# A macaron layer on one core: the first group's stacks made by TensorE, and both score pairs of an attention set issued side by side

### What is the reference?

```python
def _L0_attn_ref(x, W1, b1, Wp, bp):
    B, S, E = x.shape                      # 4, 1024, 256
    H, d = 16, 16
    h = jnp.swapaxes((x @ W1 + b1).reshape(B, S, H, 3 * d), 1, 2)
    q, k, v = (h[..., :d], h[..., d:2 * d], h[..., 2 * d:])
    w = jnp.einsum('bhqd,bhkd->bhqk', q, k) / d ** 0.5
    mask = jnp.tril(jnp.ones((S, S)))
    w = jax.nn.softmax(w * mask - (1.0 - mask) * 1e6, axis=-1)
    a = jnp.einsum('bhqk,bhkd->bhqd', w, v)
    return jnp.swapaxes(a, 1, 2).reshape(B, S, E) @ Wp + bp

# _L0_ffn_ref: 8 experts; each takes the 256 tokens of a batch with its largest gate
# probability, gelu(xin @ w1) @ w2, times the probability, added back into its rows
x = x + 0.5 * _L0_ffn_ref(_layernorm(x), gate_w, w1, w2)
x = x + _L0_attn_ref(_layernorm(x), W1, b1, Wp, bp)
x = x + 0.5 * _L0_ffn_ref(_layernorm(x), gate_w, w1, w2)
```

### What does the change do?

The first group of the first batch no longer goes through DRAM. VectorE builds four 128x128 matrices of zeros and ones (`pick`) out of the identity, in a part of `rT_hi` that is free at that time. TensorE multiplies them with the high and low parts of queries and keys, which puts every row at its place in the stacks, in four steps (half x stack) of four matmuls with 512 columns; ScalarE copies each step's 1024 columns from `bankB` to `sq` or `sk` (with a bias of one for `sk`, for the row of ones). The order in `HEAD` changes: the clearing stands behind the transposed rows instead of ahead of them and leaves slot 0 out on GpSimd, the first sixteen maxima follow the stacks at once, the second group's queries and keys come behind them, and the values stand between the second group of maxima (one after every eight). Second part: in every set of every group, the order `scores 0, maxima, scores 1, weigh, maxima` becomes `maxima, scores 0, scores 1, maxima, weigh`, and with an odd number of maxima the larger part now comes first.

```diff
--- before.py
+++ after.py
@@ -1443,19 +1443,18 @@
 
         for i in range(N):
             share = SHARES[i] if ahead and i < len(SHARES) else []
-            cut = len(share) // 2
-            yield "scores", g, i, 0
+            cut = (len(share) + 1) // 2
             for m in share[:cut]:
                 yield ("max", g + 1) + m
+            yield "scores", g, i, 0
             yield "scores", g, i, 1
+            for m in share[cut:]:
+                yield ("max", g + 1) + m
             yield from weighed(g, i - LAG, first)
             if i == LAG - 1 and not first:
                 yield "sums", g - 1, 1
             if i == HT - 1 + LAG:
                 yield "sums", g, 0
-            for m in share[cut:]:
-                yield ("max", g + 1) + m
-
             if i == LAG and not first:
                 yield "out", g - 1, 1
             if i == HT + LAG:
@@ -1500,9 +1499,13 @@
             (3, 7): VALUES[0:1], (3, 9): VALUES[1:2], (3, 11): VALUES[2:3], (4, 1): VALUES[3:]}
     TAIL = {(4, 4): ATT, (4, 5): PROJ[:2], (4, 6): PROJ[2:] + [("send",)], (4, 7): [("gate_stats",)],
             (4, 8): [("rows",)], (4, 9): ROW, (4, 11): [("gate",)]}
-    HEAD = Segment([("clear",)] + X + [("ready",), ("qk", 4, 0), ("qk", 4, 1), ("spill", 4)]
-                   + [("stack", 4)] + VALUES + [("qk", 5, 0), ("qk", 5, 1), ("spill", 5)]
-                   + [("max", 4) + m for m in EARLY] + [("top", 4, 0), ("stack", 5)] + [("max", 4) + m for m in LATE] + [("top", 4, 1)]
+    STACK = [("pick", half, which) for half in range(2) for which in range(2)]
+    LATER = [("max", 4) + m for m in LATE]
+    PART = len(LATER) // PAIRS // 2 * 2
+    HEAD = Segment(X + [("ready",), ("clear",), ("qk", 4, 0), ("qk", 4, 1)] + STACK
+                   + [("max", 4) + m for m in EARLY] + [("qk", 5, 0), ("qk", 5, 1), ("spill", 5), ("top", 4, 0), ("stack", 5)]
+                   + [step for n in range(PAIRS) for step in LATER[PART * n:PART * (n + 1)] + VALUES[n:n + 1]]
+                   + LATER[PART * PAIRS:] + [("top", 4, 1)]
                    + list(once(group(4, first=True), {})))
     LOOP = Segment(once([s for g in (1, 2, 3, 4) for s in group(g)], {**RESIDUAL, **NEXT, **TAIL}), HEAD)
     SEARCH = {(2, 4): [("open",)], **{(2 + (5 + n) // N, (5 + n) % N): [("count", n)] for n in range(DIGITS)}}
@@ -1529,6 +1532,8 @@
         qk_hi, qk_lo = (sb(n, [P, T], F32R) for n in ("qk_hi", "qk_lo"))
         sq, sk = (sb(n, [P, NS, 2, T], F32R) for n in ("sq", "sk"))
         val = sb("val", [P, TT, NH * VW + 16], F32)
+        pick = rT_hi[:, 0, :].rearrange("k (n p m) -> k n p m", n=4, p=2)
+        ones_row = sb("ones_row", [P, 1], F32)
         ex = sb("expo", [P, NX, G, BANK], F32)
         oT = sb("oT", [P, T], F32)
         first_top = sb("first_top", [P, G, HT], F32)
@@ -1541,7 +1546,7 @@
 
         A_filled, B_filled = sem("A_filled"), sem("B_filled")
         ringA, ringB, ringO = Ring(sem("A_free"), 3), Ring(sem("B_free"), 2), Ring(sem("O_free"), 1)
-        filled, padded = sem("filled"), sem("padded")
+        filled, padded, chosen, picked = sem("filled"), sem("padded"), sem("chosen"), sem("picked")
         x_loaded, an_ready, w_ready = en.x_loaded, en.an_ready, en.w_ready
         res_loaded, hi_ready = sem("res_loaded"), sem("hi_ready")
         stacked = [sem(f"stacked{k}") for k in range(2)]
@@ -1566,7 +1571,7 @@
 
         def turn_of(g, b):
 
-            return (HG // 2) * b + g // 2 + 1
+            return (HG // 2) * b + g // 2 + g % 2
 
         def tops_of(g, half, b):
 
@@ -1584,7 +1589,7 @@
 
         def score_bank(g, b, i, p):
 
-            return 2 * (N * nth(g, b) + i) + p
+            return len(STACK) + 2 * (N * nth(g, b) + i) + p
 
         def heads(x):
 
@@ -1618,9 +1623,9 @@
                                          part[first:first + G * D, :].bitcast(F32)).then_inc(spilled, 16)
                     elif kind == "stack":
                         g, k = a[0], slot(a[0], b)
-                        if seg is HEAD and g == 4:
+                        if seg is HEAD:
                             sp.wait_ge(filled, 2)
-                        sp.wait_ge(spilled, SPILLING * (nth(g, b) + 1))
+                        sp.wait_ge(spilled, SPILLING * nth(g, b))
                         sp.sem_inc(sp_steps, 1)
                         for x in range(2):
                             for row, stack, rows, n in ((0, sq, q_rows, 2 * D), (2 * D, sq, q_rows, D), (0, sk, k_rows, D), (D, sk, k_rows, 2 * D)):
@@ -1662,8 +1667,8 @@
                     if kind == "stats":
                         gate_rstd(m1, pool, b + 1, c.power)
                     elif kind == "clear":
-                        pool.memset(sk[:].bitcast(F32), 1.0).then_inc(filled, 1)
-                        pool.memset(sq[:].bitcast(F32), 0.0).then_inc(filled, 1)
+                        pool.memset(sk[:, 1:].bitcast(F32), 1.0).then_inc(filled, 1)
+                        pool.memset(sq[:, 1:].bitcast(F32), 0.0).then_inc(filled, 1)
                         last_adds(pool)
                     elif kind == "gather":
                         pool.wait_ge(g_.table_out, 16 * (B // 2 + 1))
@@ -1736,6 +1741,18 @@
                             last = split3(bankA[:, k, :], (wqk_hi[:, ch, g % HG, :], wqk_lo[:, ch, g % HG, :]),
                                           (xT_hi[:, ch, cut], xT_lo[:, ch, cut]), ch, ch == KC - 1)
                         last.then_inc(A_filled, 1)
+                    elif kind == "pick":
+
+                        half, which = a
+                        n = STACK.index(step)
+                        pe.wait_ge(chosen, 1)
+                        A.wait_emptied(pe, ("qk", 4, half))
+                        ringB.wait_free(pe, n)
+                        cut = slice(half * HALF, (half + 1) * HALF)
+                        for p in range(2):
+                            pe.matmul(bankB[:, n % 2, p, :], pick[:, 2 * which, p, :], qk_hi[:, cut], start=True, stop=False)
+                            last = pe.matmul(bankB[:, n % 2, p, :], pick[:, 2 * which + 1, p, :], qk_lo[:, cut], start=False, stop=True)
+                        last.then_inc(B_filled, 1)
                     elif kind == "v":
                         k = A.fill(pe, step)
                         for n in range(2):
@@ -1750,8 +1767,10 @@
                         last.then_inc(A_filled, 1)
                     elif kind == "max":
                         g, h, qt, k0, k1 = a
-                        if a[1:] == EARLY[0]:
+                        if a[1:] == EARLY[0] and nth(g, b):
                             pe.wait_ge(stacked[g % 2], STACKING * turn_of(g, b))
+                        elif a[1:] == EARLY[0]:
+                            pe.wait_ge(picked, len(STACK))
                         k = A.fill(pe, step)
                         rows, _ = heads(h // 2)
                         pe.matmul(bankA[:, k, 0:k1 - k0], sq[rows, slot(g, b), h % 2, qt * P:(qt + 1) * P],
@@ -1780,7 +1799,7 @@
                         half, kt = SETS[i]
                         ringB.wait_emptied(pe, score_bank(g, b, i, 1))
                         if i == 0:
-                            pe.wait_ge(padded, 1)
+                            pe.wait_ge(padded, 2)
                         if crosses(i):
                             pe.wait_ge(masked, DIAG * nth(g, b) + crosses(i))
                         if kt == 0:
@@ -1835,10 +1854,25 @@
                     elif kind == "qk":
                         g, half = a
                         k = A.take(act, step)
-                        if half == 0 and not (seg is HEAD and g == 4):
-                            act.wait_ge(spilled, SPILLING * nth(g, b))
+                        if half == 0 and seg is HEAD and g == 5:
+                            act.wait_ge(B_filled, len(STACK))
+                        elif half == 0 and seg is not HEAD:
+                            act.wait_ge(spilled, SPILLING * (nth(g, b) - 1))
                         act.activation(qk_hi[:, half * HALF:(half + 1) * HALF], bankA[:, k, :], ACT.Identity,
                                        bias=bqk[:, g % HG:g % HG + 1]).then_inc(hi_ready, 1)
+                    elif kind == "pick":
+                        half, which = a
+                        n = STACK.index(step)
+                        act.wait_ge(B_filled, n + 1)
+                        to = (sq, sk)[which][:, 0, :, half * HALF:(half + 1) * HALF]
+                        if which:
+                            last = act.activation(to, bankB[:, n % 2, :, :], ACT.Identity, bias=ones_row[:])
+                        else:
+                            last = act.activation(to, bankB[:, n % 2, :, :], ACT.Copy)
+                        ringB.emptied(last)
+                        if step == STACK[-1]:
+                            ringB.wait_emptied(act, n)
+                            act.sem_inc(picked, len(STACK))
                     elif kind == "scores":
                         g, i, p = a
```

(9 more changed lines are left out.)

### Where does the old version spend its time?

How to read it: one execution, slowest core, us unless ns; L and a number is a source line. 1 busy time by engine, 2 the same in 40 slices (tenths; PEclk the granted TensorE clock), 3 DMA queues, 4 the chain that set the end, 5 groups by cost and what they waited for, 6 DMA issues and landing times. The chain is left out here.

```text
span 1709.3 us, 29446 instructions
## 1 busy us (share of the span) xinstructions
PE 1516.0 (89%) x10384; PEld 1086.7 (64%) x10384; DVE 1170.8 (68%) x3642; ACT 872.2 (51%) x1706; POOL 494.5 (29%) x453
## 2 busy tenths in 40 slices
PE   3499999999966889988998889988988999999996
PEld 2278899999953434454445434443447888999996
DVE  7687765667526686778787887777757678556651
ACT  1165665576620545443554345535345666656663
POOL 2123444445440121101211121112021534544453
PEclk8589999999995888888899888988688999999998
DMA  6344545465325342333243233333014545535552
GB/s 232 109 148 125 133 121 147 94 167 144 62 44 99 87 87 63 63 87 90 72 86 73 92 81 67 70 93 88 1 39 149 143 127 117 122 94 137 121 125 25
DMA packets 103185, 172.06 MB, mean 101 GB/s; under 512 B 11200, under 2 KB 83776, under 8 KB 99904
## 3 DMA queue, kind: packets, MB, share of 16 engines
q1 hardware_dynamic: 78464, 136.08, 28.8%
q0 software_dynamic: 24576, 34.10, 11.4%
HBM read 123.48 MB, written 50.59 MB: 102 GB/s over the span
## 5 line engine op out<-in xcount | busy, mean ns | idle before, releaser
L1847 ACT ACTIVATE expo_a<-bankB_a 128x1024 f32<-128x1024 f32 (+3 forms) x384 | 299.1, 810 | 325.6 <-PE bankB_a L1774 323.5
L1160 DVE TENSOR_TENSOR h_lo<-act_f,h_hi 128x512 fp32r<-128x512 f32 x256 | 176.9, 691 | 231.3 <-ACT h_hi L1115 230.7
L1757 PE MATMUL bankA_a<-sk_a,sq_a 63*128 63x512 f32 (+3 forms) x768 | 257.8, 467 | 66.1 <-DMA sk_a<-k_rows 23.0
L1113 ACT ACTIVATE act_f<-up 128x512 f32<-128x512 f32 x256 | 155.2, 606 | 283.0 <-PE up L1003 281.9
L1020 PE MATMUL down<-w_hi,h_hi 128*128 128x256 f32 x1024 | 293.6, 287 | 0.0
L1020 PE MATMUL down<-w_lo,h_hi 128*128 128x256 f32 x1024 | 289.4, 283 | 0.0
L1020 PE MATMUL down<-w_hi,h_lo 128*128 128x256 f32 x1024 | 289.3, 282 | 0.0
L1757 PEld LDWEIGHTS bankA_a<-sk_a,sq_a 63*128 63x128 f32 x768 | 122.5, 210 | 255.5 <-DVE first_top_a L1934 102.8
L1682 POOL TENSOR_SCALAR_AFFINE_SELECT expo_a<-expo_a 128x512 f32<-128x512 f32 x128 | 81.6, 639 | 550.6 <-ACT expo_a L1847 550.6
L1003 PE MATMUL up<-xs_hi,w_hi 128*128 128x512 f32 x512 | 210.7, 412 | 3.7 <-DVE xs_lo L1138 3.7
L1003 PE MATMUL up<-xs_lo,w_hi 128*128 128x512 f32 x512 | 204.1, 399 | 0.0
(11 more groups left out here) (232 smaller groups left out, 2326.8 us busy)
## 6 DMA issues: line engine op xcount, KB each, us to landing
w_in<-in_L_ffn_w_dram SPq DMA_DIRECT2D x60, 1024.0 KB, 5.5
table<-row_n SPq DMA_DIRECT2D x8, 1056.0 KB, 5.7
row_n<-x SPq DMA_DIRECT2D x8, 1024.0 KB, 9.9
sq_a<-q_rows SPq DMA_DIRECT2D x32, 256.0 KB, 5.2
sk_a<-k_rows SPq DMA_DIRECT2D x32, 256.0 KB, 6.7
xin<-in_L_attn_x_dram SPq DMA_DIRECT2D x4, 1024.0 KB, 9.3
q_rows<-qk_hi_a SPq DMA_DIRECT2D x16, 256.0 KB
q_rows<-qk_lo_a SPq DMA_DIRECT2D x16, 256.0 KB
```

What stands on the lines that cost most here:

```text
L1113: act.activation(act_f[:, j % 2, :], up[:, j % 2, :], ACT.Gelu)
L1160: dve.tensor_tensor(h_lo[:, k % HR, :], act_f[:, j % 2, :], h_hi[:, k % HR, :].bitcast(F32), ALU.subtract).then_inc(h_ready, 1)
L1757: pe.matmul(bankA[:, k, 0:k1 - k0], sq[rows, slot(g, b), h % 2, qt * P:(qt + 1) * P], sk[rows, slot(g, b), h % 2, k0:k1], start=True, stop ...
L1847: ringB.emptied(act.activation(ex[:, i % NX, p:G:2, 0:HALF - cols(i)], bankB[:, p, :, 0:HALF - cols(i)], ACT.Exp, scale=SCALE))
```

### What were the times without the change?

| quantity | value |
|---|---|
| time, median of 3 runs | 1707.23 us |
| lowest and highest | 1704.4 and 1709.07 us |
| the profiled execution's time | 1710.97 us |
| its span in the trace | 1709.3 us |
| TensorE matmul, busy | 1516.0 us (89%) |
| VectorE, busy | 1170.8 us (68%) |
| ScalarE, busy | 872.2 us (51%) |
| GpSimd, busy | 494.5 us (29%) |
| mean granted TensorE clock | 0.906 of full speed |

### What was predicted before the run?

The prediction took the head's maxima to be bound by VectorE, and the long stretch by neither TensorE nor VectorE, which wait for each other. 1707 - 19 (head) - 5 (order) = 1683 us, 1666 to 1698 us in 8 of 10 cases.

### Faster or slower?

Run time went up by 0.68%.

| | before | after |
|---|---|---|
| median of 15 runs each, taken in turns | 1705.19 us | 1715.99 us |
| ratio after/before, 95% interval | | 1.0068 (1.0047 to 1.009) |
| span of the profiled execution | 1709.3 us | 1717.3 us |
| first maxima start at | 524.04 us | 500.67 us |
| first and last exponential start at | 553.1 and 1272.0 us | 544.2 and 1280.4 us |

The kernel became slower by 0.7%, some 11 us; 1683 us had been forecast. The head starts its maxima 23.4 us earlier, but at the first exponential only 8.9 us of that are left, and from the first to the last exponential the kernel after takes 736.2 us against 718.9. Behind the last exponential both take 437 us.

The account below looks back on a forecast made before the run.

Parts of the forecast that it names:

- The forecast of the order: In every set: weighing and scores at different places between the maxima even out VectorE's gaps, winning 5 us.
- The way in which it might become slower: Pairs side by side: TensorE waits 0.15 us for ScalarE's second exponential in 192 sets, 29 us, giving 1717 us; slower 0.07.
- The forecast of the head: First group's stacks: without the DRAM trip maxima start at 498 to 500 us instead of 524; net 19 us less.
- 6 us given back to VectorE's work: Head: values (four of 0.69 us) and second group's low parts (two of 0.75 us) now stand between maxima, with gaps.
- the 5 estimated: Head: four ScalarE copies of 1024 columns, about 1 us each, behind the first picking matmuls, an estimate of 5 us.
- The second group's transfers: Head: they start about 5 us before they did and should land just before they are wanted.
- The sum: Whole kernel: head's 19 us and order's 5 us off 1707 us give 1683 us.

Follow-up runs that it names:

- pairs first: Against the kernel before, on its old head: sets go scores 0, scores 1, first half of maxima, weighing, second half of maxima; 1689.9 us, ratio 0.990.

### Why the head gained less than forecast and the new order of the sets cost more than the head gave

**The main cause.** In the new order a set begins with the first half of the maxima, so these come directly behind whatever stands between sets. Maxima need a bank of `bankA`, and TensorE takes its instructions in their order. Behind queries and keys, whose bank goes through ScalarE and then VectorE, TensorE stops at the first half of the maxima, with both score pairs behind it, though these wait for nothing of VectorE there. Behind a long step of VectorE the free banks still take the first half and the score pairs go, but TensorE stops at the second half, with the weighing, the next maxima and so the next scores behind it. With the new order alone the kernel took 1735.1 us (ratio 1.018); with the same cycle of work, pairs side by side as well, but the set begun at the scores ("pairs first" below) it took 1689.9 us (0.990). The place where the set begins is worth 45 us (47 by the ratios), and it turned a gain into a loss. Between the first and the last exponential TensorE stops for over 1 us some 40 times with the new order alone, 67 us in all, against 13 times and 32 us with the set begun at the scores and 10 times and 23 us before the change.

The trace shows both kinds. With the new order alone, behind queries and keys (timeline; idle before, and what ended it, in brackets):

```profile
790.32 0.38 PE L1756 MATMUL bankA_a<-sk_a,sq_a 63*128 63x256 f32 x2
...
791.15 0.75 DVE L1919 SCALAR_TENSOR_TENSOR qk_lo_a<-bankA_a,bqk,qk_hi_a 128x512 fp32r<-128x512 f32 x1 [3.78 <-ACT qk_hi_a L1839]
...
791.96 0.44 PE L1756 MATMUL bankA_a<-sk_a,sq_a 63*128 63x384 f32 x1 [1.25 <-DVE qk_lo_a L1919]
...
791.96 0.61 PE L1773 MATMUL bankB_a<-sq_a,sk_a 64*128 64x384 f32 x3
```

TensorE stops for 1.25 us at the third maximum, and the scores go with it when the low part is done. In that kernel 25 such waits make 28.6 us, and no weighing stands between any of them and the scores. Behind the moments, in the seventh set of a batch's second group:

```profile
810.62 0.50 PE L1756 MATMUL bankA_a<-sk_a,sq_a 63*128 63x512 f32 x2
810.81 2.70 DVE L141 BATCH_NORM_STATS2 stats_x<-row_n 128x6 f32<-128x256 f32 x8
810.96 0.77 PE L1773 MATMUL bankB_a<-sq_a,sk_a 64*128 64x512 f32 x4
...
811.56 0.28 PE L1756 MATMUL bankA_a<-sk_a,sq_a 63*128 63x256 f32 x1
...
813.66 0.64 DVE L145 BATCH_NORM_AGGREGATE mean_var_x<-stats_x 128x2 f32<-128x6 f32 x8
...
815.15 0.58 PE L1756 MATMUL bankA_a<-sk_a,sq_a 63*128 63x256 f32 x1 [3.31 <-DVE first_top_a L1933]
...
815.66 1.94 PE L1789 MATMUL bankO_a<-expo_a,val_a 128*32 128x512 f32 x8
...
817.52 1.12 PE L1798 MATMUL bankA_a<-ident,oT_a 128*128 128x128 f32 x4
...
818.57 0.79 PE L1756 MATMUL bankA_a<-sk_a,sq_a 63*128 63x512 f32 x2
...
819.16 1.05 PE L1773 MATMUL bankB_a<-sq_a,sk_a 64*128 64x512 f32 x4
...
819.84 1.02 ACT L1846 ACTIVATE expo_a<-bankB_a 128x1024 f32<-128x1024 f32 x1 [6.34 <-PE bankB_a L1773]
```

VectorE does the moments. Three maxima and the four score matmuls between them go, and TensorE waits 3.31 us for a bank at the fourth maximum. Behind it stand the weighing, the output's transposes and two more maxima, so the next four score matmuls come 8.2 us after the last four; ScalarE stands still for 6.34 us. Waits of this kind, for the reduction of earlier maxima, make 43.8 us in that kernel, and all 59 of them have the weighing between them and the next scores. The same place with the pairs first:

```profile
797.14 1.07 PE L1790 MATMUL bankO_a<-expo_a,val_a 128*32 128x512 f32 x8
797.26 2.37 DVE L141 BATCH_NORM_STATS2 stats_x<-row_n 128x6 f32<-128x256 f32 x7
...
801.27 0.38 PE L1757 MATMUL bankA_a<-sk_a,sq_a 63*128 63x256 f32 x1 [2.75 <-DVE first_top_a L1934]
...
802.52 0.84 PE L1774 MATMUL bankB_a<-sq_a,sk_a 64*128 64x512 f32 x4
...
803.06 1.94 ACT L1847 ACTIVATE expo_a<-bankB_a 128x1024 f32<-128x1024 f32 x2 [4.69 <-PE bankB_a L1774]
```

There is a wait here too, 2.75 us, but the weighing has gone ahead of it, and the scores follow its end by 1.25 us and not by 4.

In the kernel after the change TensorE's waits between the first and the last exponential begin with (in total, times, longest):

```profile
PE bankA_a L1776 <- DVE first_top_a L1975: 43.9, 55, 3.4
PE bankA_a L1776 <- DVE qk_lo_a L1961: 29.1, 25, 1.2
...
PE bankB_a L1793 <- ACT expo_a L1881: 1.2, 4, 0.4
```

and in the kernel before with

```profile
PE bankA_a L1757 <- DVE first_top_a L1934: 19.7, 17, 2.6
PE bankA_a L1757 <- DVE tops_a L1938: 10.5, 32, 0.6
...
PE bankA_a L1757 <- DVE qk_lo_a L1920: 7.0, 14, 0.5
```

Each kind was moved by itself on the new order: queries and keys ahead of the scores gave back about 18 us, the other steps (moments, normalised rows, values and the like) about 25 us, 42 of the 45 to 47 us that all of them give. Neither kind is the cause by itself.

**How the waits became time.** Between the new order alone and the same cycle with the pairs first, idle time is the smaller part of the loss. Windows over the stretch of the exponentials (length, busy PE, PEld, DVE, ACT, POOL, granted clock, DMA share, GB/s), first with the new order alone, then with the pairs first:

```profile
553.50:1296.00 742.50, 637.92 (x4060) 335.93 (x4057) 542.73 (x1674) 338.20 (x472) 109.33 (x138) 0.86 0.31 71
```

```profile
553.70:1249.60 695.90, 605.54 (x4062) 317.53 (x4060) 544.12 (x1680) 336.53 (x472) 109.60 (x138) 0.91 0.33 75
```

The stretch is 46.6 us longer. TensorE's idle time (length less busy) is 104.6 against 90.4 us, 14 us more; its busy time is 32 us more for the same instructions, and busy time times granted clock is the same, 549 and 551 us. So two thirds of the loss between these two are matmuls at the lower of the clock's levels, 1.2 instead of 2.4 GHz.

From the kernel before to the kernel after the change it is otherwise. The same windows, before and after:

```profile
553.10:1273.00 719.90, 642.53 (x4062) 318.44 (x4060) 546.32 (x1680) 344.61 (x472) 109.08 (x138) 0.88 0.32 73
```

```profile
544.20:1281.40 737.20, 631.19 (x4059) 332.02 (x4057) 543.51 (x1676) 338.13 (x472) 108.72 (x138) 0.87 0.31 71
```

The stretch is 17.3 us longer, with 28.6 us more idle time (106.0 against 77.4) and 11.3 us less busy time, since the score matmuls overlap more (below).

Of the new order alone against the pairs first, the sets 4 to 11 around the rows above show it most: with the new order

```profile
804.95:839.27 34.32, 27.63 (x148) 13.09 (x148) 25.91 (x77) 15.51 (x21) 5.09 (x5) 0.72 0.43 95
```

and with the pairs first

```profile
791.84:819.55 27.71, 23.03 (x148) 10.08 (x146) 25.93 (x78) 15.51 (x21) 5.58 (x5) 0.94 0.55 124
```

148 matmuls each, at 0.72 and at 0.94. That the lower clock follows from the waits is read from where the two come together and is not shown: no run held the waits and changed the clock, and total idle time does not rank the kernels, as the kernel before had less of it than the one with the pairs first (77.4 against 90.4 us) at a lower clock (0.88 against 0.91). The kernel before by itself, unchanged, ran from 1694.5 us at a whole-program clock of 0.916 to 1714.2 us at 0.903 in 19 executions on one chip. The Trainium skill, TensorE: Matmul & The Clock Gate, section "A second HAM failure mode: psum-queue depth-cycling", says that short stops of TensorE between groups of matmuls, where PSUM banks are cycled, make its clock swing between the two levels; the traces of the new order alone and of the pairs first agree with it, 40 and 13 stops of over 1 us at 0.86 and 0.91; the trace of the kernel before, 10 stops at 0.88, doesn't follow the count.

**The forecast of the order: 5 us won, by evener gaps for VectorE.** This is the step that failed, in sign and size: the order alone, on the old head, cost about 30 us (ratio 1.018). It looked at the cycle of a plain set, where maxima, scores and weighing do alternate more evenly, and not at what comes in between sets. Queries and keys come there in 14 of the 16 groups and top in 15, in one group of a batch also the moments and normalised rows of the next. With the pairs apart the same displacement is worth even more: the cycle of before with a set begun at the maxima took 1771.1 us, ratio 1.038.

**The way in which it might become slower: pairs side by side wait for the second exponential.** It named a loss of 29 us and a time of 1717 us, near the measured 30 and 1716.0, for a reason that isn't there, so that its number came out is luck. TensorE's matmuls waited 1.2 us in all for exponentials at the scores. Pairs side by side are a gain: ratio 0.990 with sets begun at the scores, and 1.018 against 1.038 with sets begun at the maxima. The page's row of the score matmuls shows a part of it, first before, then after the change:

```profile
L1774 PE MATMUL bankB_a<-sq_a,sk_a 64*128 64x512 f32 (+3 forms) x768 | 200.3, 433 | 4.1 <-DMA sq_a<-ntopT_a 4.0
```

```profile
L1793 PE MATMUL bankB_a<-sq_a,sk_a 64*128 64x512 f32 (+3 forms) x768 | 139.3, 390 | 1.5 <-ACT expo_a L1881 1.2
```

Busy time is counted once where matmuls overlap. The mean of one falls by 10% and the sum by 30%, so the four matmuls, on two halves of the rows in turn, overlap more. The Trainium skill, TensorE: Matmul & The Clock Gate, section "The mechanism", has weights loaded beside a running matmul only where their groups of rows differ. The smaller sum fits that, but no run here put two matmuls on the same rows side by side.

**The forecast of the head: first maxima 25 us earlier without the trip through DRAM, 6 us given back to VectorE's work, 19 us won.** The mechanism of the first part was right and the amount given back was mis-sized. The maxima start 23.4 us earlier, at 500.67 us instead of 524.04. Building the matrices put 2.01 us ahead of the picking, and picking and copying took 6.8 us instead of the 5 estimated. From the first maxima to the first exponential it then takes 43.5 us instead of 29.1: 14.4 us are given back and not 6. The sum counted VectorE's own time for the values and the second group's low parts (2.8 and 1.5 us), but not that VectorE would stand idle for them. In this stretch of the kernel after, VectorE waited:

```profile
DVE val_a L1965 <- PE bankA_a L1702: 8.1, 4, 2.4
...
DVE qk_lo_a L1961 <- ACT qk_hi_a L1861: 3.8, 2, 2.5
```

That is 8.1 us for four values, since their twelve matmuls take some 2.6 us each time at the lower clock and three banks don't cover that, and 3.8 us for the second group's high parts. Own time and waits make 16.2 us, less some short waits that went. The forecast took the stretch to be bound by VectorE alone. Before the change VectorE was busy for 26.0 and TensorE for 24.5 of the 29.1 us between the first maxima and the first exponential; after it they are busy for 30.8 and 38.6 of 43.5 us, so TensorE has become the busier one, at a mean clock of 0.65. The head alone, with the old order in the sets, gained all the same: 1690.4 us against 1708.3, ratio 0.991, about 15 us. Only 12.0 us of that stand at its first exponential. Its stretch of the exponentials was also 9 us shorter than before (710.9 against 719.9 us) for the same work, at a granted clock of 0.91 against 0.88 and with more idle time (83.5 against 77.4 us); why the clock was higher there is open, so that the gain comes near the 19 us is partly luck. In the whole change the first exponential is 8.9 us earlier; of the 3.1 us that it lacks, 1.8 are there at the first maxima already (500.67 against 498.85 us), and ahead of the first scores now stand maxima for the second group too.

**The second group's transfers would start about 5 us earlier and land just in time.** Right in the main: the writing started 2.4 us earlier and the reading 6.5 us, and the second group's maxima waited 0.2 us for them.

**The sum.** 0.991 for the head times 1.018 for the order is 1.009; the change measured 1.0068 (1.0047 to 1.009). Within the intervals of these ratios nothing else is needed.

### What carries over to other kernels?

In an engine's fixed order, ask of each instruction what it needs, and put behind a step that keeps a shared bank or a slower engine busy the work that needs neither; here scores behind the steps between sets, instead of maxima, with the weighing ahead of the maxima that may stop, were worth 45 us of 1700. An order judged by its steady cycle can be undone by the few steps that come in between, so compare cycles with those steps in them. Work moved out of a wait into a stretch bound by another engine costs that engine not only its own time for it but also the wait for its producer, which was nearly three times as much here (8.1 us beside 2.8 for the values).

### What was not expected of the hardware?

Two thirds of the 46.6 us between two places for the same steps are matmuls at a lower granted clock, 0.86 against 0.91 over some 700 us, beside 14 us more idle time; that the stops lowered it is not shown. In the head TensorE was busy for 20.6 of 24 us and still had a mean clock of 0.60; before the change it was busy for 1.06 of those 24 us, at 0.59. Matmuls of 512 columns there began to take 0.63 instead of 0.40 us at 495 us, behind an idle time of 2.01 us.
